# Cosine product kept in PSUM, one copy per search step, layer weights paced one by one

**Profiler page.** One profiled execution on the slowest core, in us unless ns is written; L12 is line 12 of the kernel. 1 busy time (PEld: TensorE's weight loads), 2 busy tenths in 40 slices (PEclk: granted clock), 3 DMA queues, 4 the chain that ended last, 5 costly groups with the idle time before them and its releaser, 6 DMA issues. The chain is left out here.

```text
span 198.8 us, 6680 instructions; the slowest of 8 cores (193.4 to 198.8 us)
## 1 busy us (share of the span) xinstructions
...
## 2 busy tenths in 40 slices
PE   8999997958999999999999979999999999999990
...
DVE  1607897974688997495659997888958999966494
ACT  2025635842699898988769568986975988797930
...
PEclk9999999995899999999999999999999999999999
DMA  4481954978610000000001110201010002201001
GB/s 106 115 284 54 214 124 106 212 235 215 197 49 3 3 3 3 0 3 3 3 17 43 31 26 0 49 8 30 0 43 17 0 5 54 57 5 27 3 0 54
DMA packets 9195, 11.94 MB, mean 60 GB/s; under 512 B 1566, under 2 KB 6216, under 8 KB 9164
## 3 DMA queue, kind: packets, MB, share of 16 engines
...
## 5 line engine op out<-in xcount | busy, mean ns | idle before, releaser
L1097 DVE TENSOR_REDUCE gm<-pair 128x2 f32<-128x1024 f32 x32 | 37.9, 1217 | 9.2 <-PE pair L630 9.1
L630 PE MATMUL pair<-vt,probs 128*64 128x65 f32 x1024 | 36.9, 228 | 3.1 <-issue 3.1
L630 PEld LDWEIGHTS pair<-vt,probs 128*64 128x64 f32 x1024 | 33.1, 141 | 9.2 <-issue 5.9
L838 ACT ACTIVATE probs<-pair 128x1024 f32<-128x1024 f32 x32 | 32.3, 1022 | 5.5 <-PE pair L630 5.1
L1232 POOL TENSOR_TENSOR rn<-rn,neg_half 128x8 f32<-128x8 f32 x16 | 27.1, 1695 | 1.3
L630 PE MATMUL pair<-wqkv,h_t 128*128 128x512 f32 x48 | 24.3, 604 | 0.0
L982 DVE TENSOR_TENSOR work<-pair,rot 128x512 f32<-128x512 f32 x32 | 21.2, 679 | 1.3 <-ACT work L838 1.2
L630 PE MATMUL pair<-heat 128*128 128x512 bf16 x71 | 19.8, 428 | 0.9 <-POOL heat L1241 0.9
L1232 POOL TENSOR_TENSOR work<-work,rn 128x512 f32<-128x512 f32 x16 | 16.6, 1042 | 5.5 <-DVE work L982 4.4
L838 ACT ACTIVATE wexp<-pair,wm 128x128 f32<-128x128 f32 x64 | 17.9, 379 | 2.3 <-DVE wm L1162 2.2
L1312 POOL CAST gb<-gm 128x4 bf16<-128x4 f32 x16 | 3.2, 199 | 23.3 <-DVE gm L1097 23.3
(11 more groups left out here) (163 smaller groups left out, 400.3 us busy)
## 6 DMA issues: line engine op xcount, KB each, us to landing
...
```

The costliest lines, as they stand in the source:

```text
L630: return pe.matmul(b_out, lhsT, rhs, start=start, stop=stop, skip_group_check=True)
L838: return act.activation(dst, src, fn, **kw)
L1097: m = dve.tensor_reduce(gm[:, i % STEP_BUFFERS, s % 2, :], bank("max", s, k), AX, ALU.max, negate=True)
```

**Old kernel.**

| what | value |
|---|---|
| three runs, median | 200.6 us (198.62, 200.6, 201.99) |
| profiled execution, its own time | 200.58 us |
| span of its slowest core | 198.8 us (cores 193.4 to 198.8) |
| PE, DVE, ACT, POOL busy | 93%, 75%, 69%, 54% |
| PE busy from 60 to 185 us | 121.86 of 125.00 us |
| granted TensorE clock, fastest core 5, slowest core 1 | 0.995, 0.980 |

**Reference program.**

```python
# attention block, 16 heads of 8, four tiles of 128 tokens
xn = _ln(x, g1, b1)
q = _lin(xn, Wq, bq).reshape(b, n, H, HD) / np.sqrt(HD)
k = _lin(xn, Wk, bk).reshape(b, n, H, HD)
score = softmax(einsum('bihd,bjhd->bhij', q, k), axis=-1)
v = _lin(xn, Wv, bv).reshape(b, n, R, HD)
out = einsum('bhij,bjrd->bihrd', score, v)
...
out = res + _lin((softmax(comp, axis=3) * out).sum(axis=3).reshape(b, n, DIM), Wf, bf)
out = out + _lin(relu(_lin(_ln(out, g2, b2), Wr1, br1)), Wr2, br2)
# two layers of local attention, 8 heads of 64, window 64
q, k, v = split(shift_token(x) @ wqkv, 3)
q = l2norm(q) * qs; k = l2norm(k) * ksc
q = q * cos * scale + rotate_half(q) * sin * scale
k = k * cos / scale + rotate_half(k) * sin / scale
x = x + local_attention(q, k, v) @ wo
a, g = split(_ln(shift_token(x)) @ w1 + b1, 2)
x = x + (a * gelu(g)) @ w2 + b2
```

**Change tried.**

- `cos` writes into the `qk` bank instead of a working tile, after `sin`; `turn` reads that bank, and frees it.
- `gturn` first copies the q rows into the bank with a product by the identity, then adds the turned maxima; one `gcopy` of 66 rows replaces two of 2 rows.
- The layer loads are split by layer and issued one by one, each behind one `pv` (`paced_by`); `h_turn` waits for its own layer's alone, once.
- All orders are new, with other heating counts.

```diff
@@ ORDERS, "PE": start
-        x_turn.0+29@0 x_turn.1+2@1 proj.0+3@0 proj.1@1 spread.1.0+10@0 spread.0.0@1 spread.1.1@2 spread.3.1@3 spread.3.0@4
-        max.1.0@01 spread.2.0@5 max.3.0@23 spread.2.1@4 spread.0.1@5 max.2.0+1@23 max.0.0@45 max.2.1@01 max.3.1+4@23 v_proj@6
...
+        x_turn.1+4@0 x_turn.0+2@1 proj.0+3@0 proj.1@1 spread.1.0+10@0 spread.1.1@1 spread.0.0@2 spread.0.1@3 max.1.0@01
+        spread.3.1@4 max.0.0@23 spread.3.0@5 spread.2.0@4 max.1.1@01 spread.2.1@2 max.3.0@45 gturn.0.0@3 st.0.0+3@23 max.2.0@01
...
+LOADS, FIRST = (9, 7), (2, 1)
+def paced_by(l, i):
+    n = 3 * i // 2 if l == 0 else 13 + 2 * i
+    return "pv", n % SLOTS, n // SLOTS
...
-                add(("qk", l, j, a), "PE", [*shifted, tile_before("qkT", l, j, 2, a)], "one", ("cos", l, j, a))
+                add(("qk", l, j, a), "PE", [*shifted, tile_before("qkT", l, j, 2, a)], "one", ("turn", l, j, a))
...
                     elif kind == "gturn":
+                        n = gb.shape[-1]
+                        mm(z[0:n, 0:2 * P].rearrange("p (u n) -> p u n", u=2), identb[:, 0:n], qs[:, 2 * g:2 * g + 2, tokens_of(k)],
+                           True, False)
                         for u in range(2):
-                            m = mm(z[0:gb.shape[-1], u * P:(u + 1) * P], gb[:, step_of(g, k) % STEP_BUFFERS, u, :], identb[:, :])
+                            m = mm(z[0:n, u * P:(u + 1) * P], gb[:, step_of(g, k) % STEP_BUFFERS, u, :], identb[:, :], False, u == 1)
...
                     elif kind == "gcopy":
-                        rr = slice(BLOCK * r + MAX_ROW, BLOCK * r + MAX_ROW + MAX_ROWS)
-                        m = A(qs[rr, 2 * g:2 * g + 2, k * P:(k + 1) * P],
-                              bank("gturn", g, k)[rr, 0:2 * P].rearrange("p (u n) -> p u n", u=2), ACT.Copy)
+                        m = A(qs[0:n, 2 * g:2 * g + 2, tokens_of(k)],
+                              bank("gturn", g, k)[0:n, 0:2 * P].rearrange("p (u n) -> p u n", u=2), ACT.Copy)
...
-                        m = TT(work[:, j % 2, int(kind == "cos"), a, :].rearrange("p (h f e) -> p h f e", f=2, e=DH // 2),
-                               z, w, ALU.mult)
+                        to = bank("qk", l, j, a) if kind == "cos" else work[:, j % 2, 0, a, :]
+                        m = TT(to.rearrange("p (h f e) -> p h f e", f=2, e=DH // 2), z, w, ALU.mult)
                     elif kind == "turn":
-                        x = work[:, j % 2, 1, a, :]
-                        m = TT(x, x, work[:, j % 2, 0, a, :], ALU.add)
+                        m = TT(work[:, j % 2, 1, a, :], bank("qk", l, j, a), work[:, j % 2, 0, a, :], ALU.add)
...
                     elif kind == "load_layers":
                         for a in range(2):
                             sp.wait_ge(*upto("stack", a, QUADS - 1))
-                        for dst, src in layer_loads[3 * k:3 * k + 3]:
-                            sp.dma_start(dst, src).then_inc(s, 16)
+                        sp.wait_ge(*upto(*paced_by(l, i)))
+                        sp.dma_start(*layer_loads[l][i]).then_inc(s, 16)
```

More of the change, by code:

```diff
@@ L74 @@
[L74 to L97, removed]
@@ new lines @@
+        v_proj@6 st.1.0@45 max.0.1@23 max.3.1@01 gturn.1.0+1@6 out_turn@4 pv.1.0@5 st.2.0@23 max.0.2@01 pv.0.0@6 max.4.0@23
+        max.2.1@45 st.3.0+2@01 pv.2.0@6 max.5.0@23 max.6.0@01 max.7.0+1@45 pv.3.0@6 out_back@2 gturn.2.0@3 gturn.0.1@6
+        max.1.2@45 st.5.0@23 max.7.1@01 gturn.3.0+1@6 st.4.0@23 max.3.2@45 pv.5.0@7 st.6.0@01 max.4.1@23 pv.4.0@6 st.7.0@45
+        max.6.1@01 max.5.1@23 pv.6.0@6 st.0.1@45 max.7.2@01 pv.7.0@7 gturn.1.1@6 gturn.3.1@4 gturn.0.2@5 gturn.2.1@7 st.1.1@23
+        max.2.2@01 pv.0.1@6 st.3.1@45 max.6.2@23 st.2.1@01 pv.1.1@7 st.4.1@45 max.5.2@23 max.4.2@01 pv.2.1@6 pv.3.1@7 st.5.1@23
@@ new lines @@
+        max.0.3@45 pv.4.1@6 st.6.1@01 max.2.3@23 st.7.1@45 gturn.1.2@6 pv.5.1@7 st.0.2@23 max.1.3@01 max.5.3@45 pv.7.1@7
+        att_turn.0@2 gturn.3.2@3 st.2.2@01 max.3.3@67 gturn.2.2@2 wf.0@3 pv.6.1@4 pv.0.2@5 st.1.2@01 st.3.2@67 max.4.3@23
+        pv.2.2@4 pv.1.2@0 n2_turn.0@1 st.5.2@67 max.7.3@23 pv.3.2@0 st.4.2@45 max.6.3@67 st.6.2@23 pv.5.2@1 pv.4.2@4 gturn.0.3@5
+        m1.0.0@1 att_turn.1@0 m1.0.1@4 st.7.2@23 st.0.3@67 gturn.1.3@0 wf.1@5 m2.0@1 pv.6.2@4 pv.7.2@5 st.2.3@67 st.1.3@01
+        pv.0.3@4 pv.2.3@5 h_turn.0.0@0 n2_turn.1@1 st.3.3@67 gturn.3.3@2 gturn.2.3@3 m1.1.1@5 m1.1.0@1 qk.0.0.0@0 m2.1@1
@@ new lines @@
+        qk.0.0.1@5 pv.1.3@1 st.4.3@67 st.5.3@23 pv.3.3@4 pv.4.3@6 att_turn.2@1 h_turn.0.1@4 st.6.3@23 st.7.3@67 wf.2@1
+        qk.0.1.0@4 pv.5.3@5 pv.6.3@0 pv.7.3@1 n2_turn.2@5 qkT.0.0.0@0 qk.0.1.1@1 m1.2.0@5 qkT.0.0.1@0 m1.2.1@4 v.0.0@6 s.0.0@23
+        m2.2@0 v.0.1@4 qkT.0.1.0@0 pT.0.0.0@5 att_turn.3@5 pT.0.0.1@2 h_turn.0.2@3 wf.3@5 o.0.0.0@7 o.0.0.1@6 qk.0.2.1@5
+        n2_turn.3@4 qk.0.2.0@7 m1.3.1@6 m1.3.0@4 qkT.0.1.1@0 oT.0.0@1 m2.3@6 s.0.1@23 wo.0.0@6 v.0.2@0 h_turn.0.3@1 shift.0.0@6
@@ new lines @@
+        qkT.0.2.1@4 pT.0.1.1@5 qk.0.3.1@1 qk.0.3.0@2 n_turn.0.0@3 pT.0.1.0@4 qkT.0.2.0@7 mg.0.0.1@3 mg.0.0.0@6 mg.0.0.2@5
+        o.0.1.1@4 o.0.1.0@7 s.0.2@01 oT.0.1@7 qkT.0.3.1@4 ma.0.0.0@3 ma.0.0.2@5 v.0.3@6 ma.0.0.1@7 wo.0.1@4 mlp2.0.0@7
+        qkT.0.3.0@5 shift.0.1@4 pT.0.2.1@7 h_turn.1.0@0 pT.0.2.0@1 s.0.3@23 o.0.2.0@7 o.0.2.1@5 n_turn.0.1@4 qk.1.0.1@6
+        pT.0.3.0@7 mg.0.1.2@4 oT.0.2@5 mg.0.1.1@1 qk.1.0.0@0 pT.0.3.1@2 wo.0.2@5 o.0.3.0@3 o.0.3.1@2 shift.0.2@5 mg.0.1.0@7
+        v.1.0@6 oT.0.3@1 ma.0.1.1@7 ma.0.1.2@4 qkT.1.0.1@3 ma.0.1.0@2 n_turn.0.2@1 wo.0.3@5 mlp2.0.1@4 mg.0.2.0@1 mg.0.2.1@5
@@ new lines @@
+        mg.0.2.2@6 h_turn.1.1@7 shift.0.3@4 ma.0.2.0@1 ma.0.2.1@0 ma.0.2.2@5 qk.1.1.1@6 qkT.1.0.0@7 mlp2.0.2@5 n_turn.0.3@4
+        qk.1.1.0@0 mg.0.3.1@1 mg.0.3.0@4 s.1.0@23 h_turn.1.2@1 mg.0.3.2@7 ma.0.3.1@5 v.1.1@4 ma.0.3.2@1 ma.0.3.0@5 qk.1.2.0@7
+        mlp2.0.3@5 qk.1.2.1@1 pT.1.0.1@0 h_turn.1.3@5 qkT.1.1.0@6 pT.1.0.0@2 qkT.1.1.1@3 qk.1.3.1@5 s.1.1@67 o.1.0.1@0 o.1.0.0@4
+        qkT.1.2.0@3 qk.1.3.0@2 v.1.2@1 qkT.1.2.1@6 pT.1.1.1@3 pT.1.1.0@0 oT.1.0@4 s.1.2@67 o.1.1.1@3 o.1.1.0@0 qkT.1.3.1@5
@@ new lines @@
+        v.1.3@4 wo.1.0@3 pT.1.2.1@5 qkT.1.3.0@2 shift.1.0@3 oT.1.1@6 pT.1.2.0@7 s.1.3@01 o.1.2.1@2 o.1.2.0@5 wo.1.1@4 pT.1.3.1@5
+        oT.1.2@2 shift.1.1@4 n_turn.1.0@3 pT.1.3.0@0 wo.1.2@1 mg.1.0.2@2 o.1.3.0@3 o.1.3.1@5 n_turn.1.1@4 shift.1.2@0 mg.1.0.1@1
+        oT.1.3@5 mg.1.0.0@3 mg.1.1.2@2 mg.1.1.0@4 ma.1.0.2@6 wo.1.3@7 n_turn.1.2@2 ma.1.0.1@1 ma.1.0.0@0 shift.1.3@7 mg.1.1.1@1
+        mg.1.2.2@3 ma.1.1.0@6 mg.1.2.1@2 ma.1.1.2@5 ma.1.1.1@4 mg.1.2.0@3 mlp2.1.0@1 ma.1.2.2@0 n_turn.1.3@7 ma.1.2.0@2
@@ L101 @@
+        mlp2.1.1@3 mg.1.3.2@1 mg.1.3.1@2 mg.1.3.0@6 ma.1.2.1@7 ma.1.3.2@3 ma.1.3.1@2 ma.1.3.0@6 mlp2.1.2@7 mlp2.1.3@6
     """,
     "ACT": """
-        warm load_cols load_ident x_feat.0 x_feat.1 hi.0 hi.1 mid.0 mid.1 lay_k.1 lay_k.3 lay_q_end.3 lay_q_end.2 lay_k.2
-        lay_k.0 gcopy.1.0.0 gcopy.0.0.1 gcopy.1.0.1 gcopy.0.0.0 probs.2.0 probs.0.0 probs.1.0 raw.2.0 gcopy.1.1.1 gcopy.1.1.0
-        gcopy.2.0.0 gcopy.2.0.1 probs.3.0 raw.0.0 probs.5.0 gcopy.2.1.1 raw.1.0 gcopy.2.1.0 probs.4.0 raw.3.0 gcopy.3.0.0
@@ L106 @@
[L106 to L125, removed]
+        load_cols warm load_ident x_feat.1 x_feat.0 hi.0 hi.1 mid.0 mid.1 lay_k.1 lay_k.0 lay_k.3 lay_q_end.3 lay_q_end.2
@@ new lines @@
+        lay_k.2 gcopy.0.0 probs.0.0 probs.1.0 gcopy.1.0 probs.2.0 raw.1.0 raw.0.0 probs.3.0 raw.2.0 raw.3.0 out_copy gcopy.2.0
+        gcopy.0.1 probs.5.0 gcopy.3.0 probs.4.0 probs.6.0 raw.4.0 probs.7.0 raw.5.0 raw.6.0 probs.0.1 raw.7.0 gcopy.1.1
+        gcopy.3.1 gcopy.0.2 probs.1.1 gcopy.2.1 probs.3.1 probs.2.1 raw.0.1 probs.4.1 raw.1.1 lexp.0 raw.2.1 probs.5.1 raw.4.1
+        raw.3.1 probs.6.1 probs.7.1 raw.5.1 probs.0.2 gcopy.1.2 raw.7.1 att_feat.0 gcopy.3.2 gcopy.2.2 probs.2.2 raw.6.1
+        probs.1.2 probs.3.2 lexp.1 raw.1.2 raw.2.2 raw.0.2 probs.5.2 n2_feat.0 probs.4.2 probs.6.2 raw.5.2 raw.3.2 raw.4.2
@@ new lines @@
+        gcopy.0.3 att_feat.1 relu.0.1 relu.0.0 probs.7.2 gcopy.1.3 probs.0.3 raw.6.2 raw.7.2 probs.2.3 probs.1.3 lexp.2 raw.2.3
+        n2_feat.1 h_feat.0.0 relu.1.1 relu.1.0 raw.0.3 gcopy.2.3 sq.0.0.0 probs.3.3 sq.0.0.1 gcopy.3.3 probs.4.3 raw.1.3
+        probs.5.3 raw.3.3 raw.4.3 att_feat.2 h_feat.0.1 probs.6.3 sq.0.1.0 probs.7.3 raw.6.3 raw.5.3 raw.7.3 n2_feat.2
+        qk_feat.0.0.0 sq.0.1.1 qk_feat.0.0.1 lexp.3 relu.2.1 v_nat.0.0 relu.2.0 wexp.0.0.0 wexp.0.0.1 p_feat.0.0.0 att_feat.3
+        p_feat.0.0.1 h_feat.0.2 v_nat.0.1 qk_feat.0.1.0 sq.0.2.1 n2_feat.3 relu.3.1 relu.3.0 qk_feat.0.1.1 sq.0.2.0 o_f.0.0
@@ new lines @@
+        wexp.0.1.1 h_feat.0.3 wexp.0.1.0 qk_feat.0.2.1 keep.0.0 sq.0.3.1 p_feat.0.1.1 n_feat.0.0 p_feat.0.1.0 qk_feat.0.2.0
+        v_nat.0.2 sq.0.3.0 gelu.0.0.2 gelu.0.0.1 gelu.0.0.0 o_f.0.1 qk_feat.0.3.1 wexp.0.2.1 wexp.0.2.0 qk_feat.0.3.0
+        p_feat.0.2.1 p_feat.0.2.0 keep.0.1 h_feat.1.0 v_nat.0.3 wexp.0.3.0 n_feat.0.1 sq.1.0.1 wexp.0.3.1 o_f.0.2 p_feat.0.3.0
```

(69 more changed lines are left out.)

83 lines of the change are left out of this document (34 added, 49 removed).

**Predicted.** The prediction took TensorE's start, a disturbance near 42 us and, from about 50 to 185 us, nearly always busy TensorE to bound the kernel. 200.6 - 4 - 4.5 - 1 = 191 us, range 186 to 196.5.

**Outcome.** The edit saved 4.5% of the run time.

| | before | after |
|---|---|---|
| median of the runs | 200.04 us (4 runs) | 190.63 us (189.55 to 191.39, 4 runs) |
| ratio | | 0.9546, 95% interval 0.9427 to 0.9666 |
| profiled execution, its own time | 200.58 us | 189.55 us |
| span of the slowest core (all cores) | 198.8 us (193.4 to 198.8) | 187.8 us (184.4 to 187.8) |
| PE, DVE, ACT, POOL busy | 93, 75, 69, 54% | 94, 80, 70, 57% |

A forecast was written before the change was run, and what follows sets the result against it.

The forecast's parts named there:

- The start: Before the first transpose: 16 heating matmuls instead of 41 let transposes start near 7.7 instead of 12.6 us; 4 us counted.
- The stop: TensorE's 3.14 us stop near 42 us, taken for an instruction fetch behind the layer loads; pacing them gives 4.5 us.
- The steady part: From about 50 to 185 us: fewer copies save ScalarE 5.9 us, added products cost TensorE 1.8 us; 1 us gained.
- The way to slower: Before 50 us little heat lowers the clock, longer-held banks stall local layers: near 205 us; slower by over 2% 0.05.

**Why the time was forecast well, and which terms were mis-sized.**

**What made the kernel faster.** Two delays ahead of TensorE's dense part: heating that held back the first transpose, and a stop near 42 us, with a stretch at half clock behind it on four of the eight cores. The kernel before with only these two removed (4 heats instead of 29, layer loads paced) took 192.06 us, 8.7 us less than the runs of the kernel before beside it (200.8 us); the whole change gave 9.4 (200.04 to 190.63). Cutting the heats alone gave 4.4 us, pacing alone 4.6.

**The start.** The prediction read 41 heats up to 12.78 us against an input ready at 7.63, and counted 4 us of the 5. The first transpose moved from 12.62 to 7.35 us and the cut alone gave 4.4 us. This step held: of the lead of 5.3 us about 0.9 did not reach the end, and 1 had been allowed for the dense stretch from 20 to 40 us. With the cut alone seven cores then waited 0.32 to 2.25 us for the stacked k rows, two in the kernel before. One size was off without harm: the 16 heats left were to take 4.6 us at the mean rate of all 41, 0.289 us, and took 6.15, as the first heats are slower than the rest (the 25 others took 5.70 of the 11.85 us). They ended at 7.08 us, still ahead of the input.

**The stop.** The prediction took it for an instruction fetch held up by layer loads that were all issued together, and counted 4.5 us for pacing them. In the old orders that held: pacing alone gave 4.6 us, took the stop away on all eight cores and the half clock with it. That the loads cause the stop is thus shown. That it is the fetch, the traces show too. The stop breaks in at one and the same place in the program on every core (9 products left of a batch), and no semaphore ends it. It lasts 0.92 to 3.73 us, but on every core it ends 1.33 to 1.43 us after a 16 KB packet of the instruction queue has come in. With the loads paced, that packet starts at 36.5 to 39.3 us, instead of at 39.0 to 43.5. And with 25 heats taken out ahead of it, the stop stands 22 products further on in the program (five cores), so its place goes with how much of the program lies ahead of it, and not with the step. The transfers in the 3.2 us of the stop on the slowest core (queue: packets, MB, share of the engines):

```profile
q1 hardware_dynamic: 592, 0.55, 61.9%
q8 instruction: 1, 0.02, 1.8%
```

The Trainium skill, "Runtime: NRT & Kernel Launch", section "Instruction fetch mechanics", says that instructions stream in blocks of 16 KiB and that crossing a block boundary is mostly hidden. The packets here have that size; beside the loads the crossing was not hidden, by up to 3.73 us.

One reading beside it was wrong. The cores without the clock drop were said to end near 193.5 us, but core 0, at full clock throughout (1.000), took 197.2: it had stops of 1.21 and 1.97 us and a wait of 1.71 us for the stacked rows.

**Where that step failed.** Carried over to the whole change, "pacing the loads should give back 4 to 5 us" is wrong: the kernel after without the pacing took 191.05 us against 190.63, no difference. Summed over the eight cores up to 70 us, TensorE's stops for instructions were 19.7 us in the kernel before, 5.9 in the kernel after without the pacing (the longest 1.85) and 6.7 with it. In the new orders the pacing only moved them, from near 49 us to 62 to 65 us. Why they are short in the new orders without it is not shown; that the orders move the packets' boundaries to other products and the loads to other moments is argued, not run. Pacing and new orders are two remedies for one stop; either was enough here.

**The steady part.** The prediction gave new operations and orders 1 us, with ScalarE's saving weighed up by TensorE's added products. Beside the other two remedies they add 1.4 us (192.06 to 190.63), so the term came out, but by luck, as its parts were mis-sized. With the old operations put back into the new orders the kernel took 194.21 us, 2.4 to 3.6 us more, although TensorE then has 16 products fewer. That is also 2.2 us more than the old orders took with the same operations and the two delays removed (192.06), though their intervals overlap: with the old operations the new orders show no gain of their own as a whole. The 16 products were priced at 0.11 us each by the heating rate, which at 0.289 us for 512 columns would give 0.14; the next product starts 0.11 to 0.14 us behind one. On a core with hardly a stop, the value products then spread over 64.1 us instead of 62.3: TensorE waited 1.2 us for the copies themselves and 1.3 us for the exponentials on the same engine. And the local layers took 71.1 us instead of 70.0 from the last value product to the last projection, against 72.5 in the old orders. How much belongs to the copies and how much to the cosine was not run apart. The sum reading PSUM became 30 ns shorter and the product writing it 15 ns longer, 0.2 us in all 16 pairs, so the length of the operations does not explain the 1.1 us.

**The way to slower.** In the profiled execution the clock fell once before the end, behind a wait: the slowest core of the kernel after stood 1.61 us until the stacked q rows came, and from 28 to 35 us it was granted 0.76 of the full clock; the other seven cores had no such stretch ahead of the last microseconds. The longer hold of the banks shows no cost: the products that write them (48 of 128x512) waited 0.0 us.

The forecast of 191 us met 190.63 because the two large delays were read from the right rows. The account of single parts was less sound: the gains overlap, and their sum depends on the order in which the parts are taken away. That 4, 4.5 and 1 add up so closely is in part luck, as beside the new orders the pacing is worth nothing that shows.
